# Four index buffers, later finishing of node rows, and an older group's sums ahead of the landed group's work in a graph network's first message stage

### Which function is being tuned?

```python
h = relu(layernorm(x));  x = x + L0(h)              # attention: per node, a weighted sum / its denominator
h = relu(layernorm(x))                              # layer 1, on the new x
h_src, h_dst = h[src], h[dst]
messages = relu(concat([h_src, h_dst, edge_attr_4]) @ W_msg1 + b_msg1) @ W_msg2 + b_msg2
agg = segment_sum(messages, dst)                    # rows with equal dst are added
...                                                 # gates, layers 2 and 3
```

### Which lines change?

- The first message stage keeps four buffers of indices and key rows instead of two. SyncE loads those of group g+2 in step g, as soon as group g-2 has been gathered and its index work is done; the first two groups are loaded ahead of the loop.
- In all edge stages GpSimd waits for a step's indices after the first pair of adds to the table, not before it.
- VectorE finishes the node rows of group g-2 (`node_affine1`) after the first node sums of group g-1, not first in the step; their statistics get two buffers.
- TensorE runs `sum_equal` of group g-2 ahead of `end_sums` of group g, not behind it; ScalarE evicts it (`sums_out`) ahead of its wait for the gathered rows of group g, not behind `u`.

```diff
--- before.py
+++ after.py
@@ -159,19 +159,20 @@
-    def __init__(self, sc, which):
+    def __init__(self, sc, which, ring=2):
         self.which = which
+        self.ring = ring
         self.ticks = sc.ticks
-        self.idx = sc.sb("idx", [P, 2, 2 * T], int32)
-        self.row = sc.sb("row", [P, 2, W], int32)
+        self.idx = sc.sb("idx", [P, ring, 2 * T], int32)
+        self.row = sc.sb("row", [P, ring, W], int32)
         self.same = sc.sb("same", [P, 2, T, SET * P])
         self.junk = sc.sb("junk", [P, 2, T, SET * P])
         self.earlier = sc.sb("earlier", [P, 2, T])
         self.away = sc.sb("away", [P, 2, T])
         self.moved = sc.sb("moved", [P, 2, T])
         self.target = sc.sb("target", [P, 2, T], int32)
-        self.idx_in = sc.sem2("idx_in")
-        self.row_in = sc.sem2("row_in")
+        self.idx_in = sc.sem2("idx_in", ring)
+        self.row_in = sc.sem2("row_in", ring)
         self.same_ready = sc.sem("same_ready")
         self.earlier_ready = sc.sem("earlier_ready")
         self.away_ready = sc.sem("away_ready")
@@ -199,17 +200,18 @@
                  .rearrange("p o f -> p (o f)")).then_inc(K.row_in[s], 16)
-def index_work(nc, dve, K, c, g, k, s, summed, targets_all, make):
-
-
-
-    dve.wait_ge(K.idx_in[s], 16 * (k + 1))
-    dve.wait_ge(K.row_in[s], 16 * (k + 1))
+def index_work(nc, dve, K, c, g, k, s, summed, targets_all, make, r=None):
+    r = s if r is None else r
+
+
+
+    dve.wait_ge(K.idx_in[r], 16 * (k + 1))
+    dve.wait_ge(K.row_in[r], 16 * (k + 1))
     if past(g, 2):
         dve.wait_ge(summed, g - 1)
     for j in range(T):
-        last = nc.vector.tensor_scalar(K.same[:, s, j, :], K.row[:, s, K.set_of(j)[0] * P:(K.set_of(j)[-1] + 1) * P],
-                                       K.key(s, j), None,
+        last = nc.vector.tensor_scalar(K.same[:, s, j, :], K.row[:, r, K.set_of(j)[0] * P:(K.set_of(j)[-1] + 1) * P],
+                                       K.key(r, j), None,
                                        ALU.is_equal)
     last.then_inc(K.same_ready, 1)
     if not make:
@@ -221,14 +223,14 @@
             scale=1.0, scalar=0.0,
             op0=ALU.mult, op1=ALU.add, accum_out=K.earlier[:, s, j:j + 1])
     last.then_inc(K.earlier_ready, 1)
-    nc.vector.scalar_tensor_tensor(K.away[:, s, :], K.keys(s), -1.0, c["spare"][:, :], ALU.mult,
+    nc.vector.scalar_tensor_tensor(K.away[:, s, :], K.keys(r), -1.0, c["spare"][:, :], ALU.mult,
                                    ALU.add).then_inc(K.away_ready, 1)
     dve.wait_ge(K.earlier_ready, g + 1)
     dve.wait_ge(K.away_ready, g + 1)
     nc.vector.scalar_tensor_tensor(K.moved[:, s, :], K.earlier[:, s, :], 0.0, K.away[:, s, :], ALU.is_gt,
                                    ALU.mult).then_inc(K.moved_ready, 1)
     dve.wait_ge(K.moved_ready, g + 1)
-    nc.vector.tensor_tensor(targets_all[:, bass.ds(T * g, T)], K.moved[:, s, :], K.keys(s),
+    nc.vector.tensor_tensor(targets_all[:, bass.ds(T * g, T)], K.moved[:, s, :], K.keys(r),
                             ALU.add).then_inc(K.saved, 1)
@@ -271,22 +273,25 @@
     def step(g, k, s):
         if isinstance(g, int) and g == lag and table_clear:
             pool.wait_ge(*table_clear)
-        pool.wait_ge(K.idx_in[s], 16 * (k + 1))
+        r, s, uses = s, s % 2, K.ring // 2 * k + s // 2
         if past(g, 2):
-            free(g, k, s)
+            free(g, uses, s)
             pool.sem_inc(K.ticks, 1)
         for first in range(0, T, SET):
             if past(g, lag):
                 for j in range(first, first + SET):
                     add_rows(pool, K, table, out, out_ready, added, g - lag, (s + lag) % 2, j)
+            if first == 0:
+                pool.wait_ge(K.idx_in[r], 16 * (k + 1))
+                pool.sem_inc(K.ticks, 1)
             for j in range(first, first + SET):
                 for source, rows, at, landed in gathers:
                     pool.indirect_dma_start(
                         rows[:, s, j, :], None, source[:, :],
-                        bass.IndirectOffsetOnAxis(ap=K.idx[:, s, at + j:at + j + 1], axis=0)
+                        bass.IndirectOffsetOnAxis(ap=K.idx[:, r, at + j:at + j + 1], axis=0)
                     ).then_inc(landed[s], 16)
-    sweep(pool, groups, step)
+    sweep(pool, groups, step, K.ring)
     for g in range(groups - lag, groups):
         for j in range(T):
             add_rows(pool, K, table, out, out_ready, added, g, g % 2, j)
@@ -506,8 +511,8 @@
     sc = Scope(nc, "msg1")
-    K = Keys(sc, "dst")
     NS = 4
+    K = Keys(sc, "dst", NS)
     a_ends = sc.sb("a_ends", [P, 2, 2 * T, A0])
     a_src, a_dst = a_ends[:, :, 0:T, :], a_ends[:, :, T:2 * T, :]
     xe = sc.sb("xe", [P, 2, 2 * T, D])
@@ -532,7 +537,7 @@
     nx1 = sc.sb("nx1", [P, NS, 2, T, X1])
     nh = sc.sb("nh", [P, 2, T, D])
     nstats = sc.sb("nstats", [P, 2, T // 2, 6])
-    nstats1 = sc.sb("nstats1", [P, 2, T // 2, 6])
+    nstats1 = sc.sb("nstats1", [P, 2, 2, T // 2, 6])
     nstd, nstd1 = sc.sb("nstd", [P, 2, T]), sc.sb("nstd1", [P, 2, T])
     ninv, noff = sc.sb("ninv", [P, 2, T]), sc.sb("noff", [P, 2, T])
     nden = sc.sb("nden", [P, 2, T])
@@ -584,12 +589,13 @@
                 if past(g, 2):
                     sp.wait_ge(src_in[e], 16 * T * half(k, s))
                     sp.wait_ge(dst_in[e], 16 * T * half(k, s))
-                    sp.wait_ge(K.same_ready, g - 1)
                     sp.wait_ge(K.saved, g - 1)
                     sp.sem_inc(sc.ticks, 1)
+                if ahead(g, groups, 2):
+                    index_loads(sp, K, g + 2, k, (s + 2) % NS, idx_d, row_d)
+                if past(g, 2):
                     sp.wait_ge(x1e_ready, 2 * (g - 1))
                     sp.sem_inc(sc.ticks, 1)
-                index_loads(sp, K, g, k, e, idx_d, row_d)
                 sp.dma_start(he[:, e, :, :].rearrange("p j d -> p (j d)"), block_of(ends_h, g)).then_inc(ends_in[e], 16)
                 sp.dma_start(xe[:, e, :, :].rearrange("p j d -> p (j d)"), block_of(ends_x, g)).then_inc(ends_in[e], 16)
                 if past(g, 4):
@@ -599,8 +605,10 @@
                         sp.wait_ge(nsum_ready, 2 * (g - 2))
                         sp.sem_inc(sc.ticks, 1)
                     node_loads(g + 1, (s + 1) % NS)
+            for g in (0, 1):
+                index_loads(sp, K, g, 0, g, idx_d, row_d)
             node_loads(0, 0)
-            sweep(sp, groups, step, NS)
+            sweep(sp, groups, step, NS, 2)
             for g in range(groups - 4, groups):
                 node_stores(g, g % NS)
             for s in range(NS):
@@ -682,23 +690,21 @@
                 dve.wait_ge(nsdeg_ready, n + 1)
                 nc.vector.reciprocal(isq_all[:, bass.ds(T * n, T)], nsdeg[:, e, i, :]).then_inc(nisq_ready, 1)
                 dve.wait_ge(nsum_ready, n + 1)
-                if past(g, 1):
-                    dve.wait_ge(nx1_ready, n - 1)
-                pair_stats(nc, nstats1[:, i, :, :], nx1[:, s, i, :, 0:D]).then_inc(nstats1_ready, 1)
+                if past(g, 2):
+                    dve.wait_ge(nx1_ready, n - 3)
+                pair_stats(nc, nstats1[:, e, i, :, :], nx1[:, s, i, :, 0:D]).then_inc(nstats1_ready, 1)
             def node_affine1(g, s, i):
                 n = 2 * g + i
                 dve.wait_ge(nstd1_ready, n + 1)
                 nc.vector.reciprocal(nx1[:, s, i, :, D], nstd1[:, i, :]).then_inc(ninv1_ready, 1)
                 dve.wait_ge(ninv1_ready, n + 1)
-                nc.vector.scalar_tensor_tensor(nx1[:, s, i, :, D + 1], by_row(nstats1[:, i, :, :])[:, :, 1], -1.0,
+                nc.vector.scalar_tensor_tensor(nx1[:, s, i, :, D + 1], by_row(nstats1[:, s % 2, i, :, :])[:, :, 1], -1.0,
                                                nx1[:, s, i, :, D], ALU.mult, ALU.mult).then_inc(nx1_ready, 1)
             def step(g, k, s):
                 e = s % 2
                 if past(g, 2):
-                    for i in range(2):
-                        node_affine1(g - 2, (s - 2) % NS, i)
                     messages(g - 2, e)
                 dve.wait_ge(src_in[e], 16 * T * (half(k, s) + 1))
                 dve.wait_ge(dst_in[e], 16 * T * (half(k, s) + 1))
@@ -712,6 +718,9 @@
                 nc.vector.reciprocal(rden[:, :], den[:, :]).then_inc(rden_ready, 1)
                 if past(g, 1):
                     node_sums(g - 1, k if s else k - 1, (s - 1) % NS, 0)
+                if past(g, 2):
+                    for i in range(2):
+                        node_affine1(g - 2, (s - 2) % NS, i)
                 dve.wait_ge(ends_in[e], 32 * (half(k, s) + 1))
                 if past(g, 1):
                     dve.wait_ge(stats_ready, g)
@@ -731,7 +740,7 @@
                     node_affine(g, e, i)
                 if past(g, 1):
                     node_sums(g - 1, k if s else k - 1, (s - 1) % NS, 1)
-                index_work(nc, dve, K, c, g, half(k, s), e, summed, targets_all, True)
+                index_work(nc, dve, K, c, g, k, e, summed, targets_all, True, s)
```

(18 more changed lines are left out.)

### What does the profiler show before the change?

The page is one execution under the profiler, slowest core; times in us unless marked ns, Lnnn a source line. Parts: engine busy times, 40 slices in busy tenths (PEclk is TensorE's granted clock), DMA queues, the critical chain, the costliest instruction groups (busy, mean ns, idle before and its releaser), DMA issues. The chain is left out here.

```text
span 5046.3 us, 66536 instructions
## 1 busy us (share of the span) xinstructions
PE 3249.6 (64%) x14308; PEld 2183.9 (43%) x14308; DVE 2638.2 (52%) x9367; ACT 2593.1 (51%) x6523; POOL 2863.1 (57%) x2454
## 2 busy tenths in 40 slices
PE   0222222177777777799996888888699999722222
PEld 0111111144444444455553655555477777522222
DVE  2444444267776667588885333333288888611111
ACT  3555555354444444588885433333399999500000
POOL 3777777556666666222223777777511111377777
PEclk8555555588888888899998898998899999855555
DMA  8555555556666666465653333333334444333333
GB/s 308 146 146 146 145 146 145 128 166 175 176 176 176 176 166 163 122 207 201 206 201 131 67 66 66 66 66 66 72 126 142 143 143 141 106 60 59 61 59 47
DMA packets 417100, 669.77 MB, mean 133 GB/s; under 512 B 91554, under 2 KB 195175, under 8 KB 415324
## 3 DMA queue, kind: packets, MB, share of 16 engines
q1 hardware_dynamic: 237286, 441.38, 26.5%
q0 software_dynamic: 172480, 193.43, 20.8%
q10 hardware_dynamic: 7222, 33.88, 1.7%
HBM read 358.61 MB, written 309.81 MB: 132 GB/s over the span
## 5 line engine op out<-in xcount | busy, mean ns | idle before, releaser
L264 POOL DMA_INDIRECT agg<-msg_out,msg_target x392 | 628.3, 1603 | 327.8 <-issue 213.1
L240 PE MATMUL att_sums<-att_val,att_same 128*128 128x130 f32 x784 | 184.4, 428 | 762.7 <-ACT att_val L451 402.8
L240 PEld LDWEIGHTS att_sums<-att_val,att_same 128*128 128x128 f32 x784 | 171.8, 331 | 775.0 <-issue 775.0
L284 POOL DMA_INDIRECT att_x_ends<-in_x,att_idx x392 | 389.2, 993 | 179.5 <-issue 108.8
L240 PE MATMUL conv_sums<-conv_x_dst,conv_same 128*128 128x128 f32 x784 | 180.5, 423 | 460.7 <-DVE conv_same L211 222.8
L284 POOL DMA_INDIRECT msg_a_ends<-agg,msg_idx x392 | 384.5, 981 | 150.8 <-issue 117.9
L1210 POOL TENSOR_TENSOR gru_inv<-gru_var,power 128x4 f32<-128x4 f32 x98 | 146.8, 1498 | 506.7 <-DVE gru_var L1247 506.7
L1441 POOL DMA_DIRECT2D out_rows<-ff_res x98 | 53.0, 541 | 631.9 <-ACT ff_xw L1605 630.2
L240 PEld LDWEIGHTS conv_sums<-conv_x_dst,conv_same 128*128 128x128 f32 x784 | 168.1, 326 | 473.1 <-issue 244.5
L264 POOL DMA_INDIRECT out_rows<-conv_out,conv_target x196 | 315.6, 1610 | 89.4 <-issue 64.9
L264 POOL DMA_INDIRECT agg<-att_out,att_target x196 | 316.1, 1613 | 86.2 <-issue 55.5
(11 more groups left out here) (193 smaller groups left out, 10001.7 us busy)
## 6 DMA issues: line engine op xcount, KB each, us to landing
msg_nagg<-agg SPq DMA_DIRECT2D x98, 260.0 KB, 7.7
x<-msg_nx SPq DMA_DIRECT2D x98, 260.0 KB, 7.1
gru_x<-x SPq DMA_DIRECT2D x98, 260.0 KB, 2.8
agg<-zero SPq DMA_DIRECT2D x49, 512.0 KB
ends_x<-att_x_ends SPq DMA_DIRECT2D x49, 512.0 KB
ends_h<-att_h SPq DMA_DIRECT2D x49, 512.0 KB
msg_nx<-in_x SPq DMA_DIRECT2D x98, 256.0 KB, 6.8
msg_row<-in_dst_row SPq DMA_DIRECT2D x98, 256.0 KB, 4.2
```

The source lines that it names most:

```text
L240: product = nc.tensor.matmul(sums[:, j, 0:columns], K.same[:, s, i, (j - first) * P:(j - first + 1) * P], rows[:, s, i, :], start=(i == fi ...
L264: pool.indirect_dma_start(table[:, :], bass.IndirectOffsetOnAxis(ap=K.target[:, s, j:j + 1], axis=0), out[:, s, j, :], None, compute_op=AL ...
L284: pool.indirect_dma_start(rows[:, s, j, :], None, source[:, :], bass.IndirectOffsetOnAxis(ap=K.idx[:, s, at + j:at + j + 1], axis=0)).then ...
```

### How fast was the old version?

| | before |
|---|---|
| time, median of 3 | 5053.09 us (5042.16 to 5055.97) |
| the profiled execution | 5047.9 us, span 5046.3 us |
| mean granted TensorE clock | 0.804 of full speed |
| busy share of the span | PE 64%, DVE 52%, ACT 51%, POOL 57% |
| 1200 to 1400 us, inside the stage | PE 153.1, DVE 138.2, ACT 93.0, POOL 132.9 us busy of 200 |

### What did the forecast say?

The prediction took two competing loops to bound the first message stage, index loads and the TensorE-VectorE-ScalarE hand-over; -2.1 + 1.95 - 0.3 + 0.4 was taken as about +0.1 us a group, +5 us over 48: 5058 us, between 5015 and 5090.

### Faster or slower?

Run time stayed within half a per cent, up by 0.4%.

| | before | after |
|---|---|---|
| time, median | 5053.09 us | 5071.57 us (5065.48 to 5075.37) |
| ratio, after to before | | 1.004, 95% interval 1.0027 to 1.0053 |
| span of the profiled execution | 5046.3 us | 5072.8 us |
| message stage, first to last of its 49 roots | 1020.1 us, 21.25 a group | 1050.0 us, 21.88 a group |

A forecast was written before the change was run, and what follows sets the result against it.

The forecast's parts named there:

- Two loops compete: First message stage: index loads through VectorE and GpSimd against the TensorE, VectorE, ScalarE hand-over, which alone sets 19.46 us.
- What the buffers give: First message stage: four index buffers remove the index loop, 21.6 - 19.5 = 2.1 us a group.
- The buffers' gain and the sums' cost add up: First message stage: -2.1 us for the buffers and +1.95 us for the sums were added as separate terms.
- What the sums cost in front: TensorE, first message stage: older group's 16 matmuls ahead of the landed group's sums delay these by 1.95 us.
- the strongest way to the other side: Clock doesn't fall, half the sums' time hides behind VectorE's node work: 20.5 us a group, 5001 us; faster had 0.28.
- The eviction of the sums leaves the path: ScalarE: the 0.57 us eviction leaves the path between normalised and flipped rows, counted as 0.3 us saved a group.
- The last two terms: First message stage: -0.3 us for the eviction off the path and +0.4 us for the lower clock, a group.
- The lower clock after the longer idle time: TensorE idles about 6 us before the flips, after which the granted clock may be lower: 0.4 us a group.
- The four terms: Per group: buffers -2.1, sums in front +1.95, eviction off the path -0.3, lower clock +0.4 us.
- the likeliest case: The whole kernel at 5058 us, about +0.1 us a group, +5 us over 48 groups.
- The other stages stay as they are: The edge stages other than the first message stage were forecast to keep their times.

### Why was the prediction right in its two loops and short on the size?

The main cause of the measured outcome: the older group's sums were moved from a place where TensorE idled to a place in the loop that sets the pace of the stage, and cost more there than the index buffers give. With TensorE's order alone put back the kernel took 5008.14 us instead of 5071.57, 63 us less; with the sums and their eviction in front as the only change it took 5077.28 us, against 5053.09 before.

Below, the root is ScalarE's square root of a group's edge statistics, one a group; the flips are TensorE's transposes of the rows that ScalarE has normalised with it; after them ScalarE evicts the hidden layer, and from there it is one more leg to the next root.

- **Two loops compete, and the index buffers take one away.** Right for the kernel before. With the four index buffers, and GpSimd's later wait for them, as the only changes that act on this loop the kernel took 5008.61 us (ratio 0.9913), and the way from the hidden layer's eviction to the next root was 8.0 us in all groups, where before it was 8.0 to 14.7. How much of this the buffers give and how much the later wait is not shown.
- **What the buffers give: 2.1 us a group.** Too large, and the step that most of the miss comes from. The average of 21.6 us was read from 13 groups that were slower than the rest; over the whole stage it is 1020.1 / 48 = 21.25. And the other end of the difference, 19.5 us for a group whose gathered rows had landed in time, isn't reached by the buffers alone: a group takes 20.45 us. They give 0.80 us a group. Of the 1.3 us that the late rows had cost (9.31 - 8.01) the way from root to hidden layer takes 0.47 back (12.41 against 11.94), because TensorE runs more of it at the lower clock.
- **The buffers' gain and the sums' cost add up.** Not as forecast. The sums in front make a group so slow that the rows are hardly late with two buffers either: 21.86 us a group with two, 21.88 with four. The changed kernel has nothing left for the buffers to give.
- **What the sums cost in front: 1.95 us.** Right within 0.2. The leg in which they stand is 9.8 us in every group but the first with them in front, against 8.0 with nothing else in it; the next matmuls start 1.79 us after them. So the strongest way to the other side, 5001 us with half of the sums' time hidden behind VectorE's node work, didn't come: none of it is hidden. The trace had shown that their old place was free: TensorE idled 4.27 us right behind it.
- **The eviction of the sums leaves the path, 0.3 us.** Wrong. With it in front and TensorE's order put back the kernel took 5008.14 us, with both put back 5011.71 us: no difference that counts. Where the flips run at the lower clock (0.42 us each, against 0.27) they end after ScalarE has come free: with the eviction in front ScalarE waits 0.52 us for them instead of evicting for 0.57.
- **The lower clock after the longer idle time, 0.4 us.** Wrong as a cost of this change. With TensorE's idle time cut from 6.1 to 4.3 us by as many matmuls of constants the changed kernel took 5069.34 us, and the way from root to hidden layer fell by 0.09 us only. The last two terms were wrong in opposite directions and so nearly cancel, which is luck: forecast +0.1 us together, measured 12.01 - 11.94 = +0.07 us.
- **The sum.** The four terms as given, -2.1 + 1.95 - 0.3 + 0.4, make -0.05 us a group, not the +0.1 that the forecast went on with; over 48 groups that is 7 us. Measured, from the second group on, were +0.55 us: +1.78 for the sums, -1.30 for the late rows that are gone, +0.07 for the other leg. That is 25.5 us at the end of the stage in the profiled executions and 18.5 us between the medians. The miss is the term of the index buffers, 0.8 us too large, of which the sums' smaller cost takes back 0.2. The time lay in the range of 75 us, 13.6 us above the likeliest case, on the slow side and clear of the noise (ratio 1.0027 to 1.0053); that side had been given 0.32 against 0.40 for no change.
- **The other stages stay as they are.** Right within 1 us behind this stage: from its last root to the end of the span it takes 3024.2 us before and 3025.2 after. Its first root comes 4.4 us earlier, with its first indices loaded ahead of the loop, but its first group takes 4.0 us more, so this gives nothing.

The forecast took landed groups at 19.5 us as the pace without late rows. Those groups ran more of their time at TensorE's higher clock than their neighbours: in the kernel before, between 1200 and 1900 us, the groups of 19.5 to 19.8 us had a granted clock of 0.91, the others 0.79 to 0.86. With the index buffers alone no group of that stretch reaches 0.91 any more; all have 0.83, as this one (columns as in the earlier trace rows):

```profile
1712.60:1733.02 20.42, 16.09 (x55) 9.38 (x54) 14.91 (x65) 10.38 (x28) 14.26 (x13) 0.83 0.66 183
```

Why a steady pace gets less of the clock than an alternating one was not isolated. That the clock holds the index buffers alone at 20.45 us is shown by filling TensorE's idle time there with matmuls of constants: 19.57 us a group at a granted clock of 1.00, and 4968.59 us in all, 40 us less.

The Trainium skill, page "TensorE: Matmul & The Clock Gate", section "Part 1: The HAM clock gate (the "warmup" mystery)", says that the throttled clock is the default and activity releases it, with the two levels 1.2 and 2.4 GHz. The traces agree: a granted clock of 0.83 with 4.3 us of idle time ahead of the flips in each group, 1.00 with that time filled down to 0.7 us.

### What carries over to other kernels?

Work of an older group was free here only in a place where its engine idled anyway; before moving it in front of new data, look for the idle time right behind its old place (4.27 us here for 1.8 us of work), and ask what the engine does in front once the data are no longer late. Two changes aimed at the same wait, earlier loads and older work to fill it, need not add: after the first there was no wait left for the second to fill, and it became a cost in every group. Add up the terms of a forecast once more before going on from their sum. Take the average of a mixed stage from the whole stage, and don't take the pace of its good groups as what all of them will reach.

### What did the runs show of the hardware that was not expected?

- Matmuls of constants whose results are thrown away, put into TensorE's idle time, made the kernel 40 us faster (5008.61 to 4968.59 us): the granted clock between 1200 and 1900 us rose from 0.83 to 1.00. Half as many in the changed kernel, which cut the idle time from 6.1 to 4.3 us, raised it from 0.85 to 0.89 and brought 2 us, which lies within the spread of the runs. The Trainium skill, page "Perfetto Trace Analysis", section "Matmul Optimizations", says that the matmul engine scales its power with utilization, so that back-to-back batches matter; the rows agree. The two counts of matmuls were tried in different kernels, so how the gain grows with the filled time is not shown.
- With TensorE kept busy, rows came late again in some groups: between 1600 and 1900 us VectorE waited for gathered rows six times, 9.1 us in all. GpSimd is then at the pace of the stage. In 36 groups, 1200 to 1900 us (columns as for GpSimd above):

```profile
L289 POOL DMA_INDIRECT msg_a_ends<-agg,msg_idx x288 | 282.3, 980 | 87.8 <-issue 85.9 <-DVE msg_target L253 0.9 <-ACT msg_out L773 0.9
L266 POOL DMA_INDIRECT agg<-msg_out,msg_target x143 | 229.6, 1606 | 102.0 <-DMA agg<-msg_out,msg_target 59.0 <-issue 31.3 <-DVE msg_target L253 11.6
```

  Its transfers, the gaps of 0.3 us between them and the wait of each second pair of adds for the pair before add up to 688 of 700 us (282.3 + 229.6 + 85.9 + 31.3 + 59.0).
